# Sandwich block of attention and gated feed-forward: the first loads, the first weight rounding and the unread products are reordered and cut

**Trace summary.** The page is one execution under the profiler, slowest core; times in us unless marked ns, Lnnn a source line. Parts: engine busy times, 40 slices in busy tenths (PEclk is TensorE's granted clock), DMA queues, the critical chain, the costliest instruction groups (busy, mean ns, idle before and its releaser), DMA issues.

```text
span 494.3 us, 8151 instructions
## 1 busy us (share of the span) xinstructions
PE 473.3 (96%) x2643; PEld 354.5 (72%) x2643; DVE 404.2 (82%) x1208; ACT 406.1 (82%) x715; POOL 255.9 (52%) x269
## 2 busy tenths in 40 slices
PE   8896999999999999999999999999999999989992
PEld 6665686868777776767777776767777786858671
DVE  2996888989898999889898888889898988867532
ACT  3563889999898989899898988899898988888971
POOL 4264055383827376473836366474735465373434
PEclk9998999999999999999999999999999999999997
DMA  8002010010201111020101110020101010011101
GB/s 310 11 21 46 0 23 22 15 31 3 49 16 22 44 21 44 2 63 1 42 24 21 44 44 22 1 64 2 44 0 44 1 44 0 2 42 19 46 1 42
DMA packets 22554, 16.01 MB, mean 32 GB/s; under 512 B 17648, under 2 KB 17648, under 8 KB 22512
## 3 DMA queue, kind: packets, MB, share of 16 engines
q1 hardware_dynamic: 22512, 15.48, 11.6%
HBM read 7.09 MB, written 4.19 MB: 23 GB/s over the span
## 4 chain that ended last, share of the span: by engine, by line
PE 86%; DVE 6%; ACT 4%; POOL 2%; issue 2%; POOLq 0%; DVEq 0%; ACTq 0%
PE hid_bank L327 47%; PE hid_bank L257 10%; PE score_bank L257 8%; PE score_bank L327 6%; PE score_bank L297 3%; PE hid_bank L268 3%; PE score_bank L299 3%; PE score_bank L298 3%; PE score_bank L284 3%; PE score_bank L262 3%; DVE row_max L1493 1%; DVE hA L1532 1%; POOL hC_lo L2057 1%; ACT L1220 1%; ACT gate L1181 1%
## 5 line engine op out<-in xcount | busy, mean ns | idle before, releaser
L327 PE MATMUL hid_bank<-hB_hi,w_hi 128*128 128x512 f32 x256 | 104.6, 409 | 0.2 <-DVE hB_lo L1543 0.2
L327 PE MATMUL hid_bank<-hA_hi,w_hi 128*128 128x512 f32 x256 | 104.5, 408 | 0.3 <-DVE hA L1532 0.3
L327 PE MATMUL hid_bank<-hA_lo,w_hi 128*128 128x512 f32 x256 | 101.3, 396 | 0.0
L327 PE MATMUL hid_bank<-hB_lo,w_hi 128*128 128x512 f32 x256 | 101.3, 396 | 0.0
L2057 POOL TENSOR_TENSOR hC_lo<-hC,hC_hi 128x512 fp32r<-128x512 f32 x64 | 81.3, 1290 | 38.4 <-ACT hC_hi L1192 37.9
L2023 POOL TENSOR_SCALAR ln_x_var_eps<-ln_x_mean_var 128x4 f32<-128x4 f32 x32 | 12.5, 390 | 133.5 <-DVE ln_x_mean_var L1460 132.4
L1191 ACT ACTIVATE hC<-hid_bank,columns 128x512 f32<-128x512 f32 x64 | 44.2, 691 | 28.6 <-PE hid_bank L327 27.8
L257 PE MATMUL hid_bank<-x2T,g_hi 128*128 128x512 f16 x256 | 62.9, 381 | 1.8 <-DMA x2T<-x_split 0.9
L1532 DVE SCALAR_TENSOR_TENSOR hA<-hid_bank,columns,gate 128x512 f32<-128x512 f32 x64 | 46.6, 747 | 18.9 <-ACT gate L1181 18.6
L1220 ACT ACT_TABLE_LOAD x47 | 60.3, 1283 | 1.5 <-PEq L2241 0.7
L327 PEld LDWEIGHTS hid_bank<-hA_hi,w_hi 128*128 128x128 f32 x256 | 48.3, 189 | 11.3 <-DVE hA L1532 1.5
(11 more groups left out here) (84 smaller groups left out, 1099.0 us busy)
## 6 DMA issues: line engine op xcount, KB each, us to landing
x_in<-x_dram SPq DMA_DIRECT2D x16, 256.0 KB, 2.8
out_dram<-y_out SPq DMA_DIRECT2D x16, 256.0 KB, 2.3
w_raw<-weights_dram SPq DMA_DIRECT2D x5, 512.0 KB, 6.4
w_raw<-weights_dram SPq DMA_DIRECT2D x1, 256.0 KB, 4.3
x2T<-x_split SPq DMA_TRANSPOSE x16, 3.1
columns<-columns_dram SPq DMA_DIRECT2D x1, 9.5 KB, 5.5
```

The costliest lines, as they stand in the source:

```text
L327: mm = nc.tensor.matmul(bank[:, :], lhs, rhs, start=(k == order[0] and n == 0), stop=(k == order[-1] and n == len(pairs) - 1))
```

**Old kernel.**

| | before |
|---|---|
| three runs, us | 495.88, 496.24, 496.33 (median 496.24) |
| span of the profiled execution, first to last instruction, us | 494.3 |
| busy: PE / DVE / ACT / POOL, us | 473.3 / 404.2 / 406.1 / 255.9 |
| chain that ended last, share by engine | PE 86%, DVE 6%, ACT 4%, POOL 2%, issue 2% |
| mean granted TensorE clock | 0.991 |

**Task.**

```python
def _L0_attn_ref(x, w_lhs, w_rhs):
    scores = jnp.einsum('nsd,ntd->nst', x * w_lhs, x * w_rhs)
    return jnp.einsum('nst,ntd->nsd', softmax(scores, axis=2), x)

def _L0_ffn_ref(x, ...):            # _tlin(x, w, s) = (x @ w.T) * s
    h = silu(_tlin(x, w1_w, w1_s)) * _tlin(x, w2_w, w2_s)        # 128 -> 512
    h = gelu(_tlin(h, h1_w, h1_s))                               # 512 -> 512
    h = gelu(_tlin(h, h2_w, h2_s))                               # 512 -> 512
    return _tlin(h, w3_w, w3_s)                                  # 512 -> 128

x = x + _layernorm(_L0_attn_ref(_layernorm(x), w_lhs, w_rhs))
x = x + _layernorm(_L0_ffn_ref(_layernorm(x), ...))
```

**Patch.** Batch 0 of x and the columns (scales and attention weights) are issued ahead of all weights, and part 0 of the weights is issued ahead of part 5. VectorE rounds part 2 of the weights behind the statistics of batch 0 and the product of the columns, no longer first. ScalarE sums part 5 behind the high parts of batch 0, no longer first. The first run of unread products on TensorE has 16 matmuls in place of 25.

```diff
--- before.py
+++ after.py
@@ -192,11 +192,11 @@
             def load_columns():
                 sp.dma_start(columns[:, :], columns_dram).then_inc(columns_loaded, 16)
 
+            load_x(0)
+            load_columns()
             load_weights(2)
-            load_x(0)
+            load_weights(0)
             load_weights(5)
-            load_weights(0)
-            load_columns()
             load_x(1)
             load_weights(3)
             load_x(2)
@@ -357,7 +357,7 @@
                                  stop=True).then_inc(low_gathered, 1)
 
             def start():
-                keep_warm(25)
+                keep_warm(16)
                 turn_x(0)
                 keep_warm(10)
                 scores(0, 3)
@@ -1233,10 +1233,10 @@
             act.wait_ge(columns_loaded, 16)
 
             def start():
-                sum_low_bits(5)
                 sum_low_bits(2)
                 high_xT(0)
                 high_aT(0)
+                sum_low_bits(5)
                 sum_low_bits(3)
                 sum_low_bits(0)
                 softmax(0, 3)
@@ -1569,11 +1569,11 @@
                                         ALU.add).then_inc(low_known, 1)
 
             def start():
-                round_weights(2)
                 x_statistics(0)
                 aggregate(ln_x, 0)
+                multiply_columns()
+                round_weights(2)
                 normalize_x(0)
-                multiply_columns()
                 round_weights(0)
                 low_xT(0)
                 low_aT(0)
```

**Predicted.** The prologue's chain was taken to set the time, with TensorE's unread products holding the first turn; nine fewer give 496.24 - 2.1 = 494.1 us, range 493.0 to 495.4, with the rest shifting as a block.

**Effect.** The edit hardly moved the run time (-0.27%).

| | before | after |
|---|---|---|
| runs on the same chip, us | 495.43 to 496.33, median 495.83 (6) | 494.06 to 494.72, median 494.44 (6) |
| ratio to before, 95% interval | | 0.9973 (0.9962 to 0.9984) |
| span of the profiled execution, us | 494.3 | 492.4 |

The change makes the kernel 1.3 us faster (0.0027 x 495.83), with an interval of 0.8 to 1.9 us; the medians lie 1.4 us apart.

What follows compares the result with a forecast made beforehand.

Steps and rivals of the forecast that it cites:

- the unread products, and not the data, held the first turn: Prologue: TensorE's 25 unread products run from 2.30 to 10.84 us, while the normalized batch is complete at 9.12 us.
- nine products are worth 2.1 us: Start of TensorE's list: nine unread products taken away, about 0.23 us each, bring the first turn 2.1 us earlier.
- the earlier load buys only room: Prologue: data complete near 7.5 or 8.2 us, before the products end at 8.8 us, so the load adds no gain.
- the sixteen products would end near 8.8 us: TensorE ahead of the first turn: the remaining sixteen unread products end near 8.8 us, after the normalized batch is complete.
- the times of the data would hold: Prologue, batch 0: statistics near 3.6 us, normalized batch complete near 7.5 us, or 8.2 us with the moved rounding in the way.
- nothing behind swallows the gain: Behind the first turn: the rest shifts as a block, TensorE 96% busy, no stage that could swallow 2 us.
- the stop at the branch is the weak place: TensorE near 40.6 us: 3.24 us idling, then twelve unread products in 4.35 us; the clock's return may not move along.
- The feared case: Behind the stop: all twelve products and the first matmuls at the low level, costing 1.5 to 2 us, about 496.0 us.

**Why the prediction was right.**

- **That the unread products, and not the data, held the first turn: right, and the main cause.** TensorE ran 25 matmuls that nobody reads (unread products) ahead of the first turn, the transposition of the normalized first batch, though the batch had been there since 9.12 us. The change is faster because these products are fewer: the turn moved from 10.84 to 8.70 us in the chain, 2.14 us. With the reordering alone and 25 products kept, the time was 495.99 us beside 496.01 of before: no gain.
- **That nine products are worth 2.1 us: right at the turn (2.14), too large in the time.** Measured were 1.3 us (0.8 to 1.9) in the first series of runs and 2.1 us (1.3 to 3.0) in a second. That the forecast of 494.1 us stands so near the measured 494.44 is in part luck: it started from 496.24 us, the median of three runs, where six runs give 495.83, and 495.83 - 2.1 is 493.7 us. In the profiled pair the lead was 2.17 us at the branch on the weights near 40 us and 1.60 us behind it: TensorE stood without work there for 3.80 us in place of 3.24. This stop varied from 3.12 to 3.80 us over nine profiled executions in which the code at the branch is the same, so the 0.56 us is not shown to be an effect of the change.
- **That the earlier load buys only room: half right.** It gives nothing by itself, but the cut lives on it. With 16 products and the old order of everything else TensorE waited 1.17 us for the normalized batch, and only 0.6 us came off (ratio 0.9988, 0.9975 to 1.0001; not clear of the whole change's 0.9962 to 0.9984). With the loads put back alone the ratio was 1.0000, since VectorE waited until 8.18 us for the columns; with the rounding of the weights put back alone it was 1.0008, with the turn at 10.66 us. So the cut, the loads and the rounding are each needed, and the prediction did not say how much each protects; the move of ScalarE's sum was not varied alone.
- **That the sixteen products would end near 8.8 us, behind the data: right in the profiled pair, by little elsewhere.** The figure takes over the clock of one trace. In five profiled executions with sixteen products and the new order of loads and rounding they ended at 7.55 to 8.70 us, the later the later the record of the full clock level began (5.12 to 7.65 us), and in three of them the normalized batch, complete at 7.72 to 8.14 us, ended last. So sixteen is near the balance of the two, and with twelve the turn came no more than 0.07 us earlier than with sixteen in the same series (7.82 against 7.89 us).
- **That the times of the data would hold: right.** Forecast were the statistics near 3.6 us, the normalized batch complete near 7.5 us, or 8.2 with the rounding in the way; measured were 3.47 and 7.86 us.
- **That nothing behind swallows the gain, and that the stop at the branch is the weak place: right.** From the first real matmuls behind the branch (the scores of batch 2) to the end nine profiled executions took 445.5 to 447.0 us, whatever came ahead. Right behind the stop stand twelve more unread products; they took 3.06 us in an execution at the full clock level and 5.49 us at the low one, beside 4.35 us before. The changed kernel itself spanned 492.4 us in one profiled execution and 491.2 us in another. That spread is as large as the gain, and it is why only the ratio over several runs sizes it. The feared case, in which all twelve run at the low level, was put at 1.5 to 2 us. It did come up in two variants (the old loads, and 12 products at the start), where the twelve products and the three matmuls behind them took 1.2 to 1.3 us more than before (6.57 and 6.47 against 5.30 us); the same twelve products, behind stops of about the same length, also ran in 3.06 and 4.38 us in the changed kernel itself.

**What to carry to other kernels.**

Unread products that keep TensorE's clock up set the earliest time at which what follows them in the list can start: count them against the time at which the data is there, and cut them together with what delays the data. Here 25 to 16 was worth 1.3 us with the data made earlier and 0.6 us without, though the two intervals overlap. Don't cut far past that time: with 8 the full clock level came late and the scores of the first batch started 0.8 us later than with 16, though the measured times don't separate the two. Look for the same pattern further on: with the twelve unread products behind the branch left out as well, the kernel was 4.0 us faster than before (492.62 us beside 496.41). A data-dependent branch can also go where the engine waits anyway: with the twelve kept and the branch moved from 38 us to 22 us it was 5.1 us faster than before (491.25 us beside 496.41), 3 to 4 us more than the change alone. The 1.4 us between these two ways lie inside the intervals, and they were not tried together.

**What the runs showed of the hardware.**

- The branch on a value cost TensorE 3.1 to 3.8 us without work at its old place; moved to 22 us, it left 3.00 us, whose end was set by data, and no stop at the old place. The profile gives the stop as "issue". It is not the reading of the value: that took 0.49 us from 37.59 us on in the changed kernel, and the stop began at 38.46 us. A transfer of 16 KB by an instruction queue falls in the stop and moved with the branch (39.85 us in the changed kernel, 22.91 us with the branch moved), but it was over about 1.5 us before TensorE resumed. At the old place the DMA transposition of batch 0 (x2T) ran beside the stop, at the new place it did not. What sets the stop's length was not tested.
- TensorE's first products always began at 2.30 us, but the record of the full clock level began at 7.65 us in one execution of the changed kernel and at 5.63 us in another; the first turn followed at 8.70 and 7.89 us. Over the thirteen profiled executions with 12 or more products it began at 5.12 to 8.39 us, with 8 at 10.90 us. The Trainium skill, "TensorE: Matmul & The Clock Gate", Part 1, says that the moment depends on the gate's phase at the first matmul and differs between runs of one kernel; by that, the traces agree.
- Idle time ahead of the first turn of 1.96 us (8 products) and 2.04 us (16 products, the rounding put back in front) was followed by a stretch at the low level, 0.62 us (12 products) and 1.17 us (16 products, all else as before) was not. With 8 the low level had not yet been left; with the rounding in front the record of the full level had begun at 7.48 us and ended at 10.90 us. Behind the branch 3.68 us without work was followed by the full level in one execution and 3.58 us by the low level in another, so idle time alone doesn't settle it.
- GpSimd's root took 1.58 us when VectorE's rounding of weights (5.97 to 6.66 us) ran beside it, and 1.03 us in another execution of the same kernel in which the rounding began behind it. Where the rounding began only 0.11 to 0.14 us ahead of the root's end (three variants), the root took 1.03 us too. The next pair of casts in the same two executions shows both sides: with VectorE's cast of 128x1024 first (0.68 us) GpSimd's cast of 128x512 beside it took 1.00 us, and with GpSimd's first (0.61 us) VectorE's took 1.03 us. The Trainium skill, "GPSIMD Engine Reference", Key points, says that GpSimd shares its SBUF interfaces with VectorE and contends with VectorE's instructions that have two SBUF inputs or run in a mode with two ports; the traces agree that the two contend, and no run here shows in which mode these casts ran. GpSimd's root in the two executions of the changed kernel:

```profile
5.12 1.58 POOL L2037 TENSOR_TENSOR ln_x_rstd<-ln_x_var_eps,minus_half 128x4 f32<-128x4 f32 x1
```

```profile
5.04 1.03 POOL L2037 TENSOR_TENSOR ln_x_rstd<-ln_x_var_eps,minus_half 128x4 f32<-128x4 f32 x1
```
